# A decoder layer with gathered expert rows: weighted sums in turn with the dots of the next unit

## The diff under test

The order of the steps of a unit becomes a table, `TURN`. A unit now begins with its scores; its eight dots have been done within the unit before, six of them one by one between that unit's sums. Before the first unit of a batch all eight dots are done at once. A sum no longer waits behind itself for its own end: the next sum waits for it, with the dot in between. The places of the deferred steps are moved for START (9 to 3), the rotations and BESIDE_V.

```diff
--- before.py
+++ after.py
@@ -61,8 +61,14 @@
 SLOTS = 16
 GATHERS = TT * SEL
 EUNITS = TT * EH
-STEPS = 2 * TOPK + 2
+
+
 AHEAD = 2
+TURN = ([("scores", 0)] + [("dot", e) for e in range(AHEAD)] + [("weights", 0)]
+        + [step for e in range(TOPK - AHEAD) for step in (("sum", e), ("dot", e + AHEAD))]
+        + [("sum", e) for e in range(TOPK - AHEAD, TOPK)])
+STEPS = len(TURN)
+WEIGHTS = TURN.index(("weights", 0))
 NOW_UNITS = 8
 NOW_STEPS = NOW_UNITS * STEPS
 NOW = NOW_UNITS * TOPK
@@ -71,8 +77,8 @@
 
 
 ROTATIONS = 2 * CC
-PLACES = ([9]
-          + [3] * 2 + [4] * 6 + [2]
+PLACES = ([3]
+          + [4] * 8 + [6]
           + [0, 2, 2, 2, 2, 2, 2, 2]
           + [1, 1, 1, 5, 0, 0, 1, 1]
           + [1, 2, 2, 4, 0, 1, 2, 2]
@@ -86,7 +92,7 @@
 BESIDE_NORM, BESIDE_Q2 = BESIDE_OUT + 1, BESIDE_OUT + 2
 FIRST_CROSS = BESIDE_Q2 + 1
 assert len(PLACES) == FIRST_CROSS + CROSS_UNITS and sum(PLACES) == (EUNITS - NOW_UNITS) * STEPS
-assert PLACES[START] <= TOPK + 1
+assert PLACES[START] <= WEIGHTS
 
 
 SELF_END = SELF_UNITS + 6
@@ -112,7 +118,7 @@
 def rows_left(steps):
 
     unit, s = divmod(steps, STEPS)
-    return unit * TOPK + max(0, s - TOPK - 2) // 2 * 2
+    return unit * TOPK + sum(kind == "sum" for kind, _ in TURN[:s]) // 2 * 2
 
 
 def deferred_rows(place):
@@ -725,7 +731,7 @@
 
             def expert_silus(b, steps):
                 for n in steps:
-                    if n % STEPS == TOPK - AHEAD:
+                    if TURN[n % STEPS][0] == "scores":
                         expert_silu(b, n // STEPS)
 
             def take_turned(b, u, rows_, width):
@@ -864,7 +870,7 @@
 
         @block.vector
         def _(dve):
-            count = [0]
+            count, dots_at, sum_at = [0], [0], [0]
 
             def link(ins):
 
@@ -877,8 +883,9 @@
                 ins.then_inc(dve_chain, 1)
 
             def clear_links():
+                dve.wait_ge(dve_chain, count[0])
                 dve.sem_clear(dve_chain)
-                count[0] = 0
+                count[0], dots_at[0] = 0, 0
 
             v = nc.vector
             bc = lambda ap, axis, shape: ap.unsqueeze(axis).to_broadcast(shape)
@@ -1021,20 +1028,21 @@
             def expert_step(b, n, sums_here=True):
 
                 q, s = divmod(n, STEPS)
+                kind, e = TURN[s]
                 t, h = divmod(q, EH)
                 part = slice(h * TOPK, (h + 1) * TOPK)
-                if s < TOPK - AHEAD:
-                    ins = dot(b, q, s + AHEAD)
-                    if s == TOPK - AHEAD - 1:
-                        link(ins)
-                elif s == TOPK - AHEAD:
+                if kind == "dot" and q + 1 < EUNITS:
+                    ins = dot(b, q + 1, e)
+                    if e == TOPK - 1:
+                        mark(ins)
+                        dots_at[0] = count[0]
+                elif kind == "scores":
+                    if dots_at[0]:
+                        dve.wait_ge(dve_chain, dots_at[0])
                     link(v.tensor_tensor(act_in[:, t, part], dots[:, t, part], valid[:, t, part], ALU.mult))
                     v.tensor_tensor(act_in[:, t, part], act_in[:, t, part], wlast[:, t, part],
                                     ALU.add).then_inc(act_in_ready, 1)
-                elif s <= TOPK:
-                    if q + 1 < EUNITS:
-                        dot(b, q + 1, s - TOPK + AHEAD - 1)
-                elif s == TOPK + 1:
+                elif kind == "weights":
                     dve.wait_ge(silu_ready, at(b, EUNITS, q + 1))
                     if q < NOW_UNITS:
                         link(v.tensor_tensor(gall[:, t, part], act_out[:, t, part], soft[:, t, part], ALU.mult))
@@ -1050,21 +1058,23 @@
                         ins.then_inc(weights_ready, 1)
                         dve.wait_ge(weights_ready, q - NOW_UNITS + 1)
                     mark(v.tensor_tensor(glast[:, t, part], gall[:, t, part], gvalid[:, t, part], ALU.subtract))
-                elif sums_here:
-                    e = s - TOPK - 2
+                elif kind == "sum" and sums_here:
                     g = q * TOPK + e
-                    e += h * TOPK
+                    column = h * TOPK + e
                     base = y3[:, t, :]
-                    if e == 0 and q < NOW_UNITS:
+                    if e == 0 and q < NOW_UNITS and h == 0:
                         base = x2[:, t, :]
                         if earlier(b):
                             dve.wait_ge(out_done[t], at(b, 16, 0))
-                    if e % 2 == 0 and e > 0:
+                    if e % 2 == 1:
+                        dve.wait_ge(dve_chain, sum_at[0])
+                    elif g > 0:
                         dve.wait_ge(rows_used, at(b, GATHERS // 2, g // 2))
                     ins = v.scalar_tensor_tensor(out=y3[:, t, :], in0=rowsG[:, g % SLOTS, D:EROW],
-                                                 scalar=gvalid[:, t, e:e + 1], in1=base, op0=ALU.mult, op1=ALU.add)
+                                                 scalar=gvalid[:, t, column:column + 1], in1=base, op0=ALU.mult, op1=ALU.add)
                     if e % 2 == 0:
-                        link(ins)
+                        mark(ins)
+                        sum_at[0] = count[0]
                     else:
                         ins.then_inc(rows_used, 1)
 
@@ -1161,8 +1171,10 @@
                     if k < TT:
                         route(b, k)
                     if k == TT:
-                        for e in range(AHEAD):
-                            dot(b, 0, e)
+                        for e in range(TOPK):
+                            ins = dot(b, 0, e)
+                        mark(ins)
+                        dots_at[0] = count[0]
                         route_weights(b)
                     if k >= TT:
                         for n in mlp_steps(k):
```

## What the kernel has to compute

```python
sx, ix = jax.lax.top_k(sim[0], TOPK)          # TOPK = 8, four heads
sy, iy = jax.lax.top_k(sim[1], TOPK)
...
scores, pk = jax.lax.top_k(all_scores, TOPK)
indices = jnp.take_along_axis(all_indices, pk, axis=-1)
down = down_embed[indices]
up = up_embed[indices]
w = jnp.einsum('btd,bthkd->bthk', hidden_states, down)
w = jax.nn.silu(w) * jax.nn.softmax(scores, axis=-1)
experts_states = jnp.einsum('bthk,bthkd->btd', w, up)
mlp = jax.nn.silu(hidden_states @ Wg.T) * (hidden_states @ Wu.T) @ Wd.T
return mlp + experts_states
```

## The kernel as it stood

| | before |
|---|---|
| time, median of 3 runs (us) | 3565.18 (3558.86 to 3568.36) |
| span of the profiled execution (us) | 3558.2 |
| TensorE busy | 3347.2 us, 94% |
| VectorE busy | 2786.2 us, 78% |
| GpSimd busy | 1332.3 us, 37% |
| dots (L1017), 1024 | 742.9 us busy, 82.5 us idle before them |
| sums (L1064), 944 + 16 | 718.6 us busy for the 944, 24.1 us idle before them |
| TensorE waits for the last rope addition (L431 for L892) | 48.1 us, 7 times, 7.0 at most |
| TensorE waits for the gated product (L614 for L1103) | 11.0 us, 8 times, 1.4 at most |
| 1712 to 1760 us: TensorE busy, granted clock | 46.76 of 48.00 us, 1.00 |
| 1760 to 1775 us: TensorE busy, granted clock | 7.99 of 15.00 us, 0.75 |
| 1775 to 1800 us: TensorE busy, granted clock | 23.19 of 25.00 us, 0.95 |

### Profiler output for the unedited kernel

How to read it: one execution, slowest core, us unless ns; L and a number is a source line. 1 busy time by engine, 2 the same in 40 slices (tenths; PEclk the granted TensorE clock), 3 DMA queues, 4 the chain that set the end, 5 groups by cost and what they waited for, 6 DMA issues and landing times.

```text
span 3558.2 us, 53657 instructions
## 1 busy us (share of the span) xinstructions
PE 3347.2 (94%) x16896; PEld 2053.1 (58%) x16896; DVE 2786.2 (78%) x7335; ACT 1076.4 (30%) x3401; POOL 1332.3 (37%) x1189
## 2 busy tenths in 40 slices
PE   8999999999899999999999998999989999899995
PEld 5774467744676446764477544775457744577432
DVE  2339888798877988779886897869888698886975
ACT  3541045311552015420164102641025410344111
POOL 3004642146322563126521265213643046430564
PEclk9999999999999999999999999989999999999998
DMA  3115632256223553236522374214743157331654
GB/s 124 36 38 182 229 122 96 70 195 223 92 94 103 195 197 90 82 113 213 191 86 74 128 259 153 76 70 157 261 136 98 43 182 250 115 118 41 197 169 122
DMA packets 204337, 482.35 MB, mean 136 GB/s; under 512 B 87953, under 2 KB 89361, under 8 KB 201969
## 3 DMA queue, kind: packets, MB, share of 16 engines
q0 software_dynamic: 150016, 281.21, 25.6%
q1 hardware_dynamic: 54000, 197.29, 15.5%
HBM read 734.14 MB, written 8.39 MB: 209 GB/s over the span
## 4 chain that ended last, share of the span: by engine, by line
PE 70%; DVE 17%; issue 6%; ACT 4%; POOL 2%; DMA 1%; SPq 0%; DVEq 0%; POOLq 0%; ACTq 0%
PE T L603 12%; PE S L614 11%; PE M L373 8%; PE M L603 6%; PE O L603 6%; DVE y L1064 5%; DVE rowsG L1017 4%; PE O L460 4%; PE T L445 4%; PE O L572 3%; PE S L542 2%; PE S L429 2%; PE T L558 2%; PE T L512 2%; PE S L431 1%
## 5 line engine op out<-in xcount | busy, mean ns | idle before, releaser
L1207 POOL DMA_INDIRECT rowsG<-table_dram,idx x1024 | 1131.5, 1105 | 1422.9 <-DVE y L1064 966.5
L1017 DVE CUSTOM_DVE_ANT_0 rowsG<-rowsG,x 128x512 f32<-128x512 f32 x1024 | 742.9, 767 | 82.5 <-DMA rowsG<-table_dram,idx 51.9
L1064 DVE SCALAR_TENSOR_TENSOR y<-rowsG,gvalid,y 128x512 f32<-128x512 f32 x944 | 718.6, 761 | 24.1
L714 ACT ACTIVATE pT<-T 128x512 f32<-128x512 f32 (+4 forms) x704 | 307.6, 486 | 587.0 <-PE T L445 246.7
L614 PE MATMUL S<-ring,qT 128*128 128x512 f32 x1024 | 461.8, 594 | 11.2 <-DVE qT L1103 11.0
L603 PE MATMUL T<-actT,ring 128*128 128x512 f32 x1024 | 450.7, 593 | 0.0
L614 PEld LDWEIGHTS S<-ring,qT 128*128 128x128 f32 x1024 | 193.4, 190 | 261.4 <-issue 236.3
L603 PEld LDWEIGHTS T<-actT,ring 128*128 128x128 f32 x1024 | 194.3, 190 | 241.7 <-issue 240.7
L897 DVE TENSOR_REDUCE nmax<-S 128x2 f32<-128x256 f32 (+3 forms) x256 | 209.8, 822 | 109.6 <-PE S L433 104.6
L745 ACT ACTIVATE vp<-S,nmax 128x512 f32<-128x512 f32 (+3 forms) x512 | 265.8, 530 | 96.9 <-DVE nmax L897 95.1
L1214 POOL DMA_DIRECT2D out_dram<-y x32 | 18.9, 594 | 651.9 <-DVE y L943 649.3
(11 more groups left out here) (156 smaller groups left out, 4783.8 us busy)
## 6 DMA issues: line engine op xcount, KB each, us to landing
ring<-pieces_dram SPq DMA_DIRECT2D x336, 512.0 KB, 4.7
rowsG<-table_dram,idx POOLq DMA_INDIRECT x1024, 4.7
xT<-x_feat_dram SPq DMA_DIRECT2D x8, 1024.0 KB, 8.6
xres<-x_tok_dram SPq DMA_DIRECT2D x8, 1024.0 KB, 11.6
out_dram<-y POOLq DMA_DIRECT2D x32, 256.0 KB, 3.4
ctxT<-ctx_feat_dram SPq DMA_DIRECT2D x8, 240.0 KB, 12.2
bo_all<-rows_dram SPq DMA_DIRECT2D x2, 256.0 KB, 5.7
cos<-consts_dram SPq DMA_DIRECT2D x1, 256.0 KB, 5.2
```

The costliest lines, as they stand in the source:

```text
L714: return nc.scalar.activation(dst, src, ACT.Identity, bias=bias, scale=scale)
L1017: return v.tensor_tensor_reduce(out=rowsG[:, g % SLOTS, 0:D], in0=rowsG[:, g % SLOTS, 0:D], in1=x2[:, t, :], scale=1.0, scalar=0.0, op0=AL ...
L1064: ins = v.scalar_tensor_tensor(out=y3[:, t, :], in0=rowsG[:, g % SLOTS, D:EROW], scalar=gvalid[:, t, e:e + 1], in1=base, op0=ALU.mult, op1 ...
L1207: g.indirect_dma_start(out=rowsG[:, n % SLOTS, :], out_offset=None, in_=table, in_offset=bass.IndirectOffsetOnAxis(ap=idx[:, t, e:e + 1], ...
```

## On the chip

The kernel now needs 1.7% more time.

The changed kernel took 3624.9 us (3621.5 to 3626.7, 4 runs) against 3564.8 us before: 1.0171 times as long, 95% interval 1.0157 to 1.0186, so 60 us slower.

A forecast was written before the change was run, and what follows sets the result against it. TensorE, 94% busy, was taken to set the pace where the change acts. Chunk 4 +27, rope wait -38, clock -7 and attention -7 us gave about -25 us, 3540 us, 8 times in 10 between 3508 and 3572.

The forecast's parts named there:

- Sums get cheaper with a dot between them: VectorE's expert steps: six of eight sums cost about 0.61 us instead of 0.78, some 1.0 us less per unit.
- Six more dots in chunk 4 make TensorE wait 3.4 us, +27 us: MLP chunk 4: 18 dots and sums instead of 12 before the gated product, no slack; new wait eight times.
- the attention was counted as a gain of 1 us a batch, -7 us: Attention: deferred steps save 5 us of VectorE a batch, mostly ending in waits for TensorE; 1 us counted.
- The rope wait shrinks by 5.5 us, -38 us: Batch start: TensorE's 7.0 us wait shrinks, chain starting 2.7 us sooner and running 2.8 us shorter, seven times.
- A lowered clock gives 1 us a batch back: Around the rope wait the granted clock falls to 0.75; a shorter wait returns about 1 us each, -7 us.
- The strongest other side, 3580 us,: Gathers and rope chain pace each other, wait shrinks only 2 us, chunk 4 costs full 3.7 us; slower given 0.18.

## Review

### Why the prediction was wrong

The change made the kernel slower, 3625 against 3565 us, where 3540 us was forecast. The main cause is where the steps of the new order stand. Six more dots were put ahead of the gated product of MLP chunk 4, and six deferred steps instead of two into the place between the rope additions and the first row maximum of self attention; at both places TensorE has no slack. With five steps moved out of chunk 4 and four moved behind later maxima, and the turn order kept as it is, the kernel took 3549 us: 76 us less than the changed kernel and 0.9965 times the kernel before (0.9951 to 0.9979).

Step by step:

- **Sums get cheaper with a dot between them: right, a little less than forecast.** A dot and a sum take 1.27 us instead of 1.39, so the sum costs 0.66 us where 0.61 was forecast, and VectorE is busy for 71 us less. But in most places TensorE does not wait for VectorE, so this bought little.
- **Six more dots in chunk 4 make TensorE wait 3.4 us, +27 us: the wait was right, its price too small.** The wait was 3.56 us, and TensorE's waits for gated products grew by 28.5 us. But behind it the granted clock was 0.80 for 6 us, and in seven of eight batches eight matmuls took 5.2 to 5.3 us instead of 3.7. The MLP lost 5.1 us in a batch (3.7 in the first), about 40 us. With seven steps in that chunk instead of twelve the kernel took 3577 us, 48 us less. With the old order and 18 steps there instead of 12 it was 45 us slower than the kernel before.
- **The step that failed: the attention was counted as a gain of 1 us a batch, -7 us, with no term for the place BESIDE_V.** The sum counted the steps of START and of the rotations, and left out that BESIDE_V went from 2 steps to 6. These steps stand between the last rope addition and the first row maximum, and ScalarE's exponentials and TensorE's first transposes hang on that maximum. It began 7.2 us after the last addition had begun, instead of 4.4. TensorE stood still for another 2.05 us, and it ran at the lower of its two clock levels (granted clock 0.50 to 0.55, near 1.2 GHz) until about 1373 us, some 14 us after the first scores instead of 6. Self attention lost 4.7 us a batch, 32 us in all; with the output stage (8 us gained) and cross attention (15 us lost) the attention cost 39 us where 7 were to be gained. With 2 steps in that place the kernel took 3582 us, 43 us less; with the old order and 6 steps there it was 13 us slower than with 2.
- **The rope wait shrinks by 5.5 us, -38 us: mis-sized.** It shrank from 7.0 to 5.6 us, and the whole stage gave 1.8 us a batch, about 13 us. The first rope addition did come 2.6 us sooner, as forecast (14.0 us behind the stage's first matmul instead of 16.6). But from the first rope addition to the last it took 36.8 us instead of 36.0, where 2.8 us less were forecast. Two steps more stood in it, and VectorE ran into GpSimd's multiplications by the cosine: three sums took 2.20 instead of 0.75 us, a dot 3.43 instead of 0.69 and the scores' product 1.55 instead of 0.17, in sum 8.5 us. With GpSimd multiplying half of the columns the chain took 33.6 us and the kernel 22 us less. The kernel before lost about 7.1 us in its chain to the same multiplications (4.8 us of held instructions, 2.3 us of waits for their results). The forecast had no term for them, and gathers in even pairs did not take them away.
- **A lowered clock gives 1 us a batch back: wrong sign.** It assumed that less would be lost around the rope wait; the second wait right behind the first kept the clock down for longer. Over the whole run TensorE was busy for 41 us more with the same matmuls.
- **The strongest other side, 3580 us,** named two terms that came about, a rope wait that hardly shrinks (by 1.4 us, 2 were named) and the full wait in chunk 4, and fell 45 us short for want of the place BESIDE_V and of the clock.

The parts do not add up exactly. Taken back one at a time they gave 48 and 43 us, together 76. The clock joins them: with two steps instead of six ahead of the first maximum the wait of 3.55 us in chunk 4 stayed, yet in all batches but the last the matmuls behind it ran at full clock, and cross attention was quicker after either edit. Cross attention, whose steps were not moved, took 85.3 us at a granted clock of 0.86 in the changed kernel, 79.6 to 84.0 us at 0.94 to 0.88 in the kernel before, and in one batch of another run 73.4 us at 1.00. What decides how long the clock stays down was not settled.

### What to carry to other kernels

When deferred work is moved between places, cost every place whose count rises by what waits right behind it, also those that look like the remainder of a sum: with four more steps ahead of the reduction that starts a pipeline self attention took 107.3 us, and with the same four spread behind later reductions 103.1. A wait can cost more than itself: behind 3.56 us of it eight matmuls lost 1.6 us more to the clock, and behind 4.76 us of it 2.4 us more. It need not, as the same matmuls lost nothing behind 3.55 us in another version of the kernel, so the clock's part is a range in a forecast and not a number. A better order of steps has to be paired with a new balance of the places, and is judged only then: here the order with good places is 0.35% faster, and with bad ones 1.7% slower.

### What the runs showed of the hardware

A VectorE instruction that reads two operands from SBUF was held while GpSimd ran an elementwise instruction, for about as long as that one took, even when it was tiny: the scores' product, 128x8, took 1.55 us instead of 0.17 beside a multiplication of 1.29 us. Its row begins 0.23 us ahead of GpSimd's, and still it was VectorE that waited:

```profile
1338.87 1.55 DVE L1042 TENSOR_TENSOR act_in<-dots,valid 128x8 f32<-128x8 f32 x1
...
1339.10 1.29 POOL L1242 TENSOR_TENSOR kT<-pT,cos 128x512 f32<-128x512 f32 x1
```

With half of the columns the multiplication took 0.73 us and the scores' product 1.01. `add_mlp`, which has one operand in PSUM, was not held; two of its additions took 1.29 us together while GpSimd was multiplying:

```profile
1317.56 1.29 DVE L1105 TENSOR_TENSOR y<-y,S 128x512 f32<-128x512 f32 x2 [3.30 <-PE S L620]
...
1316.56 2.50 POOL L1242 TENSOR_TENSOR qT<-pT,cos 128x512 f32<-128x512 f32 x2
```

The Trainium skill, page "SBUF — State Buffer", section "SBUF: two separate sides", says that VectorE and GpSimd share a pair of ports as an exclusive lock, taken by a VectorE operation with two SBUF inputs against a GpSimd operation that reads SBUF. On which VectorE instructions are held these rows agree: the one with two operands in SBUF took 1.55 us instead of 0.17, and two with an operand in PSUM took 1.29 us together.

The granted clock did not return with the work. After TensorE's wait for the rope addition it was 0.50 while TensorE was busy for 3.95 of 6 us, still 0.53 while it was busy for 6 of 6 us, and 1.00 only in the window after (1373 to 1379 us).
